# Attention and FFN on one core: FFN rows only centred, the tail's orders redone, the last product in two halves

## What was changed

The FFN's rows are now only centred, y = mean - x, by ScalarE straight after the statistics. The reciprocal deviation (made negative for these rows) goes into the exponential's scale and, with the reciprocal of the exponentials' sum squared, into the copy of the output scale. Routes are the bare exponentials. The softmax shifts by the smallest raw logit times the deviation. GpSimd makes the deviation in five operations, not six, and no `shift`. The orders of all engines in the last quad and in the tail are changed, the signs are made a step earlier, and the product of the last row block is in two column halves with an output write each.

```diff
-        prod_bank = [proj_bank[1]] * (B - 2) + [s_bank[0], s_bank[1]]
+        prod_bank = [proj_bank[1]] * (B - 2) + [s_bank[0]]
+        last_prod = [s_bank[1], av_bank]
...
 # sync
+            for i in range(2):
+                cols = slice(i * (D // 2), (i + 1) * (D // 2))
+                sp.wait_ge(half_out, i + 1)
+                sp.dma_start(out[B - 1][:, cols], acc[:, B - 1, cols]).then_inc(out_stored, 16)
...
 # gpsimd
-                nc.gpsimd.tensor_tensor(nwt[:, col], rstd0[:, col], rstd0[:, col], ALU.mult
-                                        ).then_inc(rstd_step, 1)
-                pool.wait_ge(rstd_step, step + 3)
-                nc.gpsimd.tensor_tensor(nwt2[:, col], nwt[:, col], vare[:, col], ALU.mult
-                                        ).then_inc(rstd_step, 1)
+                nc.gpsimd.tensor_scalar(nwt[:, col], rstd0[:, col], rstd0[:, col], vare[:, col],
+                                        ALU.mult, ALU.mult).then_inc(rstd_step, 1)
...
-            def make_shift(i):
...
             def sgn(c):
+                pool.wait_ge(ffn_in[c], 16)
                 if c == 0:
-                    pool.wait_ge(ffn_in, 16 * HC)
...
-                if last and qd == QUADS - 2 and t >= B - HC:
-                    sgn(t - (B - HC))
+                if last and qd == QUADS - 2 and 3 <= t < 3 + HC:
+                    sgn(t - 3)
...
             def final_step(t):
-                make_rstd(B + t - 1)
-                make_shift(B + t - 1)
                 if t + 1 < B:
                     p_rest(g, qd, t + 1)
+                make_rstd(B + t - 1)
+                if t >= 2:
+                    bias_add(t - 2)
+                if t >= 4:
+                    ffn_add(t - 4)
...
 # scalar
-                copy(oscale[:, b % OS], oscale_bank[b][:, :]).then_inc(oscale_copied, 1)
+                act.wait_ge(gfac_ready, b + 1)
+                nc.scalar.activation(oscale[:, b % OS], oscale_bank[b][:, :], ACT.Copy,
+                                     scale=gfac[:, b:b + 1]).then_inc(oscale_copied, 1)
...
-                act.wait_ge(gmax_ready, b + 1)
-                nc.scalar.activation(gexp[:, :], router_bank[b][:, 0:E], ACT.Exp, bias=gmax[:, :],
-                                     accum_out=gsum[:, :]).then_inc(gexp_ready, 1)
+                act.wait_ge(gbias_ready, b + 1)
+                if b >= 1:
+                    act.wait_ge(gsum_ready, b)
+                nc.scalar.activation(gexp[:, :], router_bank[b][:, 0:E], ACT.Exp, bias=gbias[:, :],
+                                     scale=rstd[:, B + b:B + b + 1]).then_inc(gexp_ready, 1)
...
-                act.wait_ge(shift_ready, b + 1)
-                nc.scalar.activation(y[:, i % 2], acc[:, b, :], ACT.Identity, bias=shift[:, i:i + 1],
-                                     scale=rstd[:, i:i + 1]).then_inc(y_ready, 1)
+                act.wait_ge(mv_ready, i + 1)
+                nc.scalar.activation(y[:, i % 2], acc[:, b, :], ACT.Identity, bias=mv[:, i, 0:1],
+                                     scale=-1.0).then_inc(y_ready, 1)

             def final_step(t):
-                if t >= 2:
-                    yt_copy(t - 2)
                 if t >= 3:
                     z_half(t - 3)
                     oscale_copy(t - 3)
+                ffn_norm(t - 1)
                 o_half(g, qd, t)
...
                     p_half(g, qd, t + 1)
+                if t + LEAD < B:
+                    exps(g, qd, t + LEAD, 1)
                 if t >= 2:
                     routet_copy(t - 2)
-                ffn_norm(t - 1)
-                if t + LEAD < B:
-                    exps(g, qd, t + LEAD, 1)
+                yt_copy(t - 1)
...
 # scalar's order in the tail, new:
+            z_half(B - 3)
+            ffn_norm(B - 1)
+            gate_exp(B - 2)
+            oscale_copy(B - 3)
+            yt_copy(B - 1)
+            routet_copy(B - 2)
+            z_half(B - 2)
+            gate_exp(B - 1)
+            oscale_copy(B - 2)
+            routet_copy(B - 1)
+            z_half(B - 1)
+            oscale_copy(B - 1)
...
 # vector
             def gate_max(b):
                 dve.wait_ge(logit_ready, b + 1)
+                nc.vector.tensor_reduce(gmin[:, :], router_bank[b][:, 0:E], AX.X, ALU.min
+                                        ).then_inc(gmin_ready, 1)
+                dve.wait_ge(gmin_ready, b + 1)
+                dve.wait_ge(rstd_ready, 2 * (B + b) + 2)
                 if b >= 1:
                     dve.wait_ge(gexp_ready, b)
-                nc.vector.tensor_reduce(gmax[:, :], router_bank[b][:, 0:E], AX.X, ALU.max, negate=True
-                                        ).then_inc(gmax_ready, 1)
+                nc.vector.tensor_scalar(gbias[:, :], gmin[:, :], rstd[:, B + b:B + b + 1], -1.0, ALU.mult,
+                                        ALU.mult).then_inc(gbias_ready, 1)
...
+            def gate_factor(b):
+                nc.vector.tensor_reduce(gsum[:, :], gexp[:, :], AX.X, ALU.add).then_inc(gsum_ready, 1)
+                dve.wait_ge(gsum_ready, b + 1)
+                nc.vector.reciprocal(grec[:, :], gsum[:, :]).then_inc(grec_ready, 1)
+                dve.wait_ge(grec_ready, b + 1)
+                nc.vector.tensor_scalar(gfac[:, b:b + 1], grec[:, :], grec[:, :],
+                                        rstd[:, B + b:B + b + 1], ALU.mult, ALU.mult
+                                        ).then_inc(gfac_ready, 1)
...
             def final_step(t):
                 accumulate(g, qd, t - 1)
                 if t >= 3:
-                    z_rest(t - 3)
+                    z_make(t - 3)
+                ffn_stats(t - 1)
                 o_scale(g, qd, t)
                 if t >= 2:
                     gate_max(t - 2)
-                ffn_stats(t - 1)
+                if t >= 3:
+                    z_rest(t - 3)
+                o_rest(g, qd, t)
                 if t + LEAD < B:
                     row_max(g, qd, t + LEAD, 0)
-                o_rest(g, qd, t)
...
+                if t >= 2:
+                    gate_factor(t - 2)
                 if t >= 3:
                     ffn_scale(t - 3)
...
-                if t >= 2:
-                    z_make(t - 2)
...
 # vector's order in the tail, new:
             accumulate(G - 1, QUADS - 1, B - 1)
+            z_make(B - 3)
             ffn_stats(B - 1)
+            gate_max(B - 2)
             z_rest(B - 3)
             gate_route(B - 2)
+            gate_factor(B - 2)
             ffn_scale(B - 3)
             z_make(B - 2)
             gate_max(B - 1)
+            z_rest(B - 2)
             gate_route(B - 1)
+            gate_factor(B - 1)
             z_make(B - 1)
             z_rest(B - 1)
             ffn_scale(B - 2)
+            last_out(B - 1, 0)
+            last_out(B - 1, 1)
...
 # tensor
+            def last_product(b):
+                half = D // 2
+                pe.wait_ge(exp_ready[1], steps(G - 1, QUADS - 1, B))
+                for s in (HI, LO):
+                    pe.wait_ge((z_hi, z_lo)[s], b + 1)
+                    for i in range(2):
+                        for c in range(HC):
+                            last = nc.tensor.matmul(last_prod[i][:, 0:half], z_pair[:, b % 2, s, c, :],
+                                                    sgnT[:, c, i * half:(i + 1) * half],
+                                                    start=(s == HI and c == 0),
+                                                    stop=(s == LO and c == HC - 1))
+                        if s == LO:
+                            last.then_inc(half_ready, 1)
...
             def final_step(t):
                 project_out(g, qd, t, (0, 1))
                 if t >= 2:
                     route_transpose(t - 2)
+                y_transpose(t - 1)
                 project_out(g, qd, t, (2, 3))
                 if t >= 2:
                     channel_scales(t - 2)
-                y_transpose(t - 1)
...
 # tensor's order in the tail
             logits(B - 2)
-            ffn_product(B - 3)
+            ffn_product(B - 3, (HI,))
+            y_transpose(B - 1)
             route_transpose(B - 2)
+            ffn_product(B - 3, (LO,))
             channel_scales(B - 2)
-            y_transpose(B - 1)
             logits(B - 1)
+            ffn_product(B - 2, (HI,))
             route_transpose(B - 1)
             channel_scales(B - 1)
-            ffn_product(B - 2)
-            ffn_product(B - 1)
+            ffn_product(B - 2, (LO,))
+            last_product(B - 1)
```

More of the change, by code:

```diff
@@ L88, in xattn_ffn @@
         nwt = sb(es, "nwt", [P, 2 * B])
-        nwt2 = sb(es, "nwt2", [P, 2 * B])
         nwt3 = sb(es, "nwt3", [P, 2 * B])
         rstd = sb(es, "rstd", [P, 2 * B])
-        shift = sb(es, "shift", [P, 2 * B])
         neg_half = sb(es, "neg_half", [P, 1])
@@ L120, in xattn_ffn @@
             oT = sb(att, "oT", [P, 2, QH, T], f32r)
-            gmax = sb(att, "gmax", [P, 1])
+            gmin = sb(att, "gmin", [P, 1])
+            gbias = sb(att, "gbias", [P, 1])
```

(102 more changed lines are left out.)

26 lines of the change are left out of this document (removed).

## The program it belongs to

```python
x = x + xattn(layernorm(x), ctx, Wq, Wk, Wv, Wo)   # keys and values: ctx and latents, 256 in all
xf = layernorm(x)                                   # (x - mean) / sqrt(var + eps)
routing = softmax(xf @ gate_w.T, axis=1)            # 8 experts
in_scale = routing @ in_channel_scale
out_scale = routing @ out_channel_scale
x = x + (xf * in_scale) @ sign(weight).T * out_scale + bias
```

## The kernel as it stood

| | before |
|---|---|
| time, median of 3 | 694.87 us |
| profiled execution | 695.12 us |
| span of its profile | 693.3 us |
| TensorE (PE) busy | 672.2 us, 97% |
| VectorE (DVE) busy | 444.4 us, 64% |
| ScalarE (ACT) busy | 354.7 us, 51% |
| GpSimd (POOL) busy | 304.5 us, 44% |
| TensorE busy 660 to 670 us, clock | 9.69 us, 1.00 |
| TensorE busy 670 to 680 us, clock | 7.98 us, 1.00 |
| TensorE busy 680 to 694 us, clock | 7.24 us, 0.76 |

### One profiled run, no edit

One profiled execution on the slowest core, in us unless ns is written; L12 is line 12 of the kernel. 1 busy time (PEld: TensorE's weight loads), 2 busy tenths in 40 slices (PEclk: granted clock), 3 DMA queues, 4 the chain that ended last, 5 costly groups with the idle time before them and its releaser, 6 DMA issues.

```text
span 693.3 us, 10261 instructions
## 1 busy us (share of the span) xinstructions
PE 672.2 (97%) x3368; PEld 563.6 (81%) x3368; DVE 444.4 (64%) x726; ACT 354.7 (51%) x889; POOL 304.5 (44%) x272
## 2 busy tenths in 40 slices
PE   6999999999999999999999999999999999989995
PEld 4888887878888888888888888888888888768774
DVE  4553233666776766777767777667766676667763
ACT  3344322755565456555655564465556545646542
POOL 4135000542374246324633463345236438854773
PEclk9999999999999999999999999999999999999998
DMA  9556447689668876656698866667877665454411
GB/s 322 216 206 242 197 197 251 200 259 265 202 183 269 264 252 202 222 187 182 198 289 256 243 207 198 194 185 249 260 253 238 190 191 206 166 141 139 146 46 45
DMA packets 90692, 144.84 MB, mean 209 GB/s; under 512 B 15192, under 2 KB 47960, under 8 KB 89616
## 3 DMA queue, kind: packets, MB, share of 16 engines
q1 hardware_dynamic: 90640, 144.19, 64.9%
HBM read 91.60 MB, written 52.56 MB: 208 GB/s over the span
## 4 chain that ended last, share of the span: by engine, by line
PE 86%; DMA 4%; DVE 3%; POOL 2%; ACT 2%; issue 1%; SPq 1%; ACTq 0%; DVEq 0%
PE bank L1088 47%; PE bank L1202 23%; PE bank L1187 11%; DMA p_park<-p_turned 2%; PE bank L1278 2%; POOL p_low L459 1%; DMA kg<-k_park 1%; DVE bank L929 1%; DMA acc<-in_x 1%; POOL wo_pair L473 1%; ACT prob L646 1%; PE bank L1097 1%; DVE stats L824 1%; PE bank L1252 1%; PE bank L1237 1%
## 5 line engine op out<-in xcount | busy, mean ns | idle before, releaser
L459 POOL TENSOR_TENSOR p_low<-p_low,p_high 128x1024 fp32r<-128x1024 f32 x64 | 153.8, 2403 | 252.3 <-ACT p_high L563 252.2
L1202 PE MATMUL bank<-wo_pair,oT 128*128 128x512 f32 x768 | 188.5, 393 | 4.3 <-DVE oT L821 3.3
L1088 PE MATMUL bank<-xT,wq_pair 128*128 128x512 f32 x768 | 185.7, 391 | 0.0
L1202 PEld LDWEIGHTS bank<-wo_pair,oT 128*128 128x128 f32 x768 | 139.3, 188 | 34.2 <-issue 5.7
L1088 PEld LDWEIGHTS bank<-xT,wq_pair 128*128 128x128 f32 x768 | 140.2, 188 | 26.8
L563 ACT ACTIVATE oT<-bank 128x512 fp32r<-128x512 f32 x64 | 38.3, 598 | 197.4 <-DVE bank L929 197.4
L646 ACT ACTIVATE prob<-bank,nmax 128x256 f32<-128x256 f32 x256 | 119.1, 471 | 32.7 <-DVE nmax L899 32.5
L914 DVE STREAM_TRANSPOSE p_turned<-prob 128x512 f32<-128x512 f32 x128 | 91.0, 711 | 61.1 <-ACT prob L646 61.1
L1088 PEld LDWEIGHTS bank<-kg,qT 128*128 128x128 f32 x768 | 108.0, 190 | 11.5 <-DMA kg<-k_park 1.2
L1088 PE MATMUL bank<-kg,qT 128*128 128x256 f32 x768 | 111.6, 283 | 1.5 <-DMA kg<-k_park 0.8
L899 DVE TENSOR_REDUCE nmax<-bank 128x2 f32<-128x512 f32 x128 | 87.6, 686 | 38.3 <-PE bank L1088 38.3
(11 more groups left out here) (89 smaller groups left out, 601.0 us busy)
## 6 DMA issues: line engine op xcount, KB each, us to landing
p_park<-p_turned SPq DMA_DIRECT2D x64, 512.0 KB, 3.7
p_low<-p_park SPq DMA_DIRECT2D x64, 512.0 KB, 4.9
r_all<-r_park SPq DMA_DIRECT2D x64, 256.0 KB, 4.5
v_park<-v_stage SPq DMA_DIRECT2D x8, 1024.0 KB, 4.1
raw_a<-in_L_xattn_Wq SPq DMA_DIRECT2D x32, 256.0 KB, 5.2
raw_b<-in_L_xattn_Wo SPq DMA_DIRECT2D x32, 256.0 KB, 4.9
k_park<-k_stage SPq DMA_DIRECT2D x8, 1024.0 KB, 3.8
kg<-k_park SPq DMA_DIRECT2D x32, 256.0 KB, 5.4
```

The costliest lines, as they stand in the source:

```text
L459: nc.gpsimd.tensor_tensor(part, part.bitcast(fp32), p_high[:, :].rearrange("p i c q -> p (i c q)"), ALU.subtract).then_inc(p_lo, 1)
L1088: last = nc.tensor.matmul(dst, left(a, c), right(b, c), start=(n == 0), stop=(n == 3 * chunks - 1))
L1202: last = nc.tensor.matmul(wo_bank[:, :], oT[:, s, h, :], wo_pair[:, w, h, :], start=((s, w) == TERMS[0] and h == 0), stop=((s, w) == TERMS ...
```

## On the chip

Run time went down by 1.2%.

The kernel takes 686.29 us (median of 4 runs, 686.13 to 686.85), against 694.58 us for the kernel before on the same chip (4 runs): a ratio of 0.9876, 95% interval 0.9864 to 0.9889. That is 8.3 us less. The profiled execution's span falls by 8.2 us, from 693.3 to 685.1 us.

The account below looks back on a forecast made before the run. TensorE was taken to bound the last quarter-pass and the tail, but not everywhere. Quad orders 2.0, signs 0.9 and tail 4.5 us sum to 7.4 us saved, so 687.5 us, range 684.5 to 691.0.

Parts of the forecast that it names:

- The copy sooner alone would bring little: Tail: last row's centred copy starts some 2.3 us sooner; pays little unless TensorE's new order also cuts work of rows 5, 6.
- The tail shrinks by 4.5 us: Tail: walking the new orders with old durations gave about 5.4 us; 4.5 was taken because the clock may fall.
- The orders in the quad save 2.0 of the 3.3 us: Last quad: statistics, z_make and accumulate ahead of o_scale, channel scales before the next attention product; about 2.0 of 3.3 us go.
- The fear of the other side: Last quad, seven steps: z_rest and routeT's copy placement add about 1 us each to oT waits; 698 us, slower chance 0.03.
- The signs made earlier save the 0.9 us: Last 94 us: signs made one step earlier, each on its own load, save about 0.9 us of TensorE's wait for GpSimd.
- The last route product, 0.92 us, loses a reciprocal: Tail: the 0.92 us route product loses the reciprocal ahead of it but gains a small bias product; no net size given.
- The last eviction in halves saves 0.6 us: End of tail: halves shorten two operations behind the last product by about 0.6 us; sixteen narrow matmuls give some 0.3 back.
- Earlier quads are hardly touched: Quads before the last: hardly touched by the change; no saving from them stands in the sum.

## Review

### Why the prediction was right, and where its terms were off

The forecast was 687.5 us (684.5 to 691.0), faster; 686.29 us were measured, and the gain of 8.3 us was forecast as 7.4. The main causes of the measured gain are two. In the tail (from the second half of the last output product to the last addition) the changed kernel gained 3.9 us, and 3.0 of them come from two parts that work only together: the last row's copy starts without waiting for its deviation, and the orders of TensorE and ScalarE put that row first. Taking either part back alone lengthened the tail from 17.00 to 20.57 us (TensorE's old order) or 20.14 us (copy made to wait); taking both back, with ScalarE's order too, gave 20.00 us, so neither brought anything without the other. And in the last quad, 2.9 us: GpSimd makes the signs (the FFN's weights reduced to their signs) one step earlier and no longer holds up the low parts of Wo, the weights of the output product. With that part alone the kernel before went from 695.85 to 692.74 us.

1. *The copy sooner alone would bring little, because TensorE has the products and scales of rows 5 and 6 in front of the last transposes; the new order cuts both sides.* Right, and shown by those four tails. The copy starts 0.1 us behind the statistics instead of 2.5 us. With the old orders of both engines the wait for the deviation cost nothing: the copy was ready 0.2 us before TensorE came to it. What the prediction did not see is ScalarE's share. With TensorE's old order but ScalarE's new one, where row 6's exponential stands behind row 7's copy, the same wait lengthened the tail from 20.57 to 22.54 us.

2. *The tail shrinks by 4.5 us.* Of the right size: 3.9 us to the last addition and 0.3 us behind it. Behind the last scales two products stood in a row for 5.13 us; a quarter of that work was to move ahead, and 3.52 us were left. The clock fell again, as the prediction allowed for, but for half as long, which accounts for a part of the gain that no order guarantees (last section).

3. *The orders in the quad save 2.0 of the 3.3 us that TensorE waits for oT, the divided attention output that the output product takes.* This step failed. The six steps in question (from the attention product of the second sequence to that of the eighth) took 55.28 us before and 54.85 us after, and 54.83 us with nothing but the signs moved: the orders there brought nothing in sum. TensorE's wait for oT in these steps fell from 3.3 to 1.0 us, but 0.8 us of waiting for z's low part and one wait of 1.2 us for p_low, the low part of the probabilities, came in: GpSimd began it only 0.06 us ahead of TensorE's attention product, having stood idle for 7.3 us until ScalarE had made the high part. The step with that wait became 0.67 us longer, the other five together 0.65 us shorter, than with only the signs moved. In the last step the period went only from 8.70 to 8.64 us: VectorE now makes z's low part behind the division, not ahead of it, so TensorE waits 0.28 us in the middle of the FFN product where it waited 0.33 us ahead of the output product. The fear of the other side, that this order would add 1 us to each step, did not come true either.

4. *The signs made earlier save the 0.9 us that TensorE waits for them.* Right in kind, far too small: with this part alone the trace is 2.5 us shorter up to the second sequence and 0.45 us in the six steps behind it, and the time 3.1 us (2.1 to 4.2). The row "0.9 us, waiting for signs" was read as the price. But the last sign ended at 602.36 us and the four low parts of Wo, 5.00 us of GpSimd's time, stood behind it in the same queue; TensorE waited for each head's part in turn and worked through its output product at GpSimd's pace. Points 3 and 4 missed by 2.0 us each, in opposite directions. That the total came out so near is luck in this part.

5. *The last route product, 0.92 us, loses a reciprocal ahead of it and gains a small bias product.* The exchange is even (0.16 us against 0.21 us). A larger effect was in the product itself: it is 128 by 16 and took 0.91 us before and 0.29 us after; the same product of the seven earlier rows took 0.23 to 0.26 us before and 0.16 to 0.17 us after. Before, GpSimd was in two bias additions that ended at 681.44 us, and the product ended at 681.47 us. In the changed kernel GpSimd waits for the routes before it starts the last bias additions. With both parts of the tail taken back the stretch from the last transposes of y to the transpose of the last route still took 3.73 us, against 4.46 us before. So by the traces some 0.6 us of the tail's gain lie here; no run takes the hold on GpSimd away by itself, so this cause is read and not shown.

6. *The last eviction in halves saves 0.6 us, and the narrow matmuls give 0.3 back.* Not settled by time: with the last product in one piece the kernel took 0.9889 (0.9868 to 0.9910) of the time before, against 0.9876 (0.9864 to 0.9889). The trace gives at most 0.5 us to the halves, of which 0.3 is the shorter last write. The narrow matmuls cost nothing to be seen: sixteen took 2.11 us with both parts of the tail taken back, eight wide ones 2.08 us with the product in one piece.

7. *Earlier quads are hardly touched.* The profile after reaches the last quad 1.10 us sooner. This can't be credited to the change: the kernel before and the one with only the signs moved, with the same code up to there but for the signs, reached it at 598.53 and 599.32 us, and six profiles with the changed code between 597.07 and 600.02 us. Without it the trace's gain is 7.1 us of 8.2.

### What to carry to other kernels

Here a shorter chain on one engine paid only when the queues of the engines behind it were re-ordered so that its result was what they took next (tails of 20.00 us with the copy late and 20.57 us with it early in the old order, 20.14 and 17.00 us in the new one); and with a late result put first, its delay stopped all that stood behind it, on TensorE (20.14 us) and on ScalarE (22.54 us). A wait's own length in the profile is not its price, in either direction: 0.9 us of waiting for the signs were worth 2.9 us, and 2.3 us less of waiting for oT were worth nothing, because other waits took their place. Look at what else stands in the releasing engine's queue, and at which wait comes next. Small operations of VectorE in the critical chain are worth a look where they run beside long GpSimd operations; in the traces, holding GpSimd's bias additions back until the routes were done went with a route product of 0.3 us in place of 0.9.

### What the runs showed of the hardware

TensorE's clock at the end of the kernel. The windows of the kernel before:

```profile
679.00:680.00 1.00, 0.73 (x7) 1.00 0.12 45
680.00:681.00 1.00, 0.00 (x0) 0.73 0.58 217
681.00:682.00 1.00, 0.21 (x1) 0.50 0.00 0
...
686.00:687.00 1.00, 1.00 (x3) 0.50 0.00 0
687.00:688.00 1.00, 1.00 (x5) 0.86 0.00 0
```

The granted clock is 0.5 (1.2 of 2.4 GHz) from about 680.5 to 687.3 us. It fell some 0.7 us into the idle time of 2.06 us that followed the narrow logits of the last row, and came back when TensorE had been busy without a gap since 682.63 us. In the changed kernel it was at half for about 3.4 us, worked out from its one-microsecond windows, after idle times of no more than 0.7 us each; with the last copy made to wait it fell twice, for 3.4 us each time; with TensorE's old order and that wait it stayed low for 10.2 us; and with the last product in one piece it did not fall before the end, although TensorE's work up to the last scales was the same as in the changed kernel, where the half clock cost 1.2 us (3.05 against 1.86 us for the same four matmuls of input scales, one of the output scale and four of row 6's product). With both parts of the tail taken back, the last scales and the whole product of row 6 took 4.86 us; at full clock, in the profile with the last product in one piece, the same scales took 0.78 us and such a product of an earlier row 1.84 us, so there it cost 2.2 us. So, by this estimate, about 1 us of the 3.0 us that the copy and the orders won hangs on the clock, and may come or go with small shifts; in none of the profiles of the four kernels with an older order or a longer wait was the half-clock time under 6.8 us in all.

VectorE beside GpSimd. The timelines of the last route product, VectorE and GpSimd, kernel before:

```profile
678.96 2.48 POOL L445 TENSOR_TENSOR acc<-acc,bias_b 128x512 f32<-128x512 f32 x2
...
680.56 0.91 DVE L971 TENSOR_SCALAR route<-gexp,grec 128x16 fp32r<-128x16 f32 x1
```

and kernel after:

```profile
674.09 1.28 POOL L455 TENSOR_TENSOR acc<-acc,oscale 128x512 f32<-128x512 f32 x1
...
675.12 0.29 DVE L966 TENSOR_SCALAR route<-gexp 128x16 fp32r<-128x16 f32 x1
```

In both the small product ends within 0.04 us of the end of GpSimd's operation (681.44 and 675.37 us). With GpSimd idle it takes 0.17 us in the changed kernel; before, where it multiplies twice, it took 0.23 to 0.26 us beside GpSimd's operations on one column. The Trainium skill, page "SBUF — State Buffer", section "Who interferes with whom", says that a VectorE operation in one of its two-port modes shares a pair of ports with GpSimd, and that whichever issues first holds the pair for its whole instruction while the other is blocked; tensor_scalar is among those that can enter such a mode, if its operands allow it. The trace agrees beside GpSimd's operations of 128x512 (0.91 and 0.29 us) and not beside a short one: in the changed kernel row 6's route product took 0.17 us from 670.81 us, wholly inside a GpSimd operation on one column that ran from 670.78 to 671.12 us. Whether the product ran in such a mode no run shows.
